# Another order for the 490 places of a two-layer transformer kernel's timetable

**Trace summary.** One profiled execution on the slowest core, in us unless ns is written; L12 is line 12 of the kernel. 1 busy time (PEld: TensorE's weight loads), 2 busy tenths in 40 slices (PEclk: granted clock), 3 DMA queues, 4 the chain that ended last, 5 costly groups with the idle time before them and its releaser, 6 DMA issues.

```text
span 202.9 us, 5301 instructions; the slowest of 8 cores (201.5 to 202.9 us)
## 1 busy us (share of the span) xinstructions
PE 190.0 (94%) x1840; PEld 159.9 (79%) x1840; DVE 164.2 (81%) x583; ACT 144.9 (71%) x400; POOL 81.4 (40%) x110
## 2 busy tenths in 40 slices
PE   7878999999999989899998999999999999999990
PEld 6667897898679977657685876978666999999990
DVE  1579999878999579989999799898881697858853
ACT  3476667747697315999769899979989498755730
POOL 3089205682342533420001200925214647958841
PEclk9999999999999999999999999999999999999997
DMA  5998001989906942003000000350405700681000
GB/s 111 199 205 174 2 5 21 118 141 264 183 15 135 176 139 88 0 0 116 5 2 0 3 0 0 94 182 2 155 6 146 271 2 3 90 283 46 5 27 26
DMA packets 11259, 17.44 MB, mean 86 GB/s; under 512 B 1632, under 2 KB 8416, under 8 KB 11232
## 3 DMA queue, kind: packets, MB, share of 16 engines
q1 hardware_dynamic: 11232, 17.10, 35.6%
HBM read 16.27 MB, written 0.82 MB: 84 GB/s over the span
## 4 chain that ended last, share of the span: by engine, by line
PE 52%; DVE 24%; issue 6%; POOL 6%; ACT 5%; DMA 3%; SPq 1%; POOLq 0%; DVEq 0%; ACTq 0%
PE outs L724 5%; DVE e L1142 5%; PE shared L739 5%; PE shared L605 4%; DVE e L1154 4%; DMA ident_x<-in_ident_x 3%; PE shared L607 3%; PE shared L606 3%; ACT e L1007 3%; PE scores L796 3%; PE turned L706 3%; PE scores L682 2%; PE shared L764 2%; PE outs L831 2%; PE turned L812 2%
## 5 line engine op out<-in xcount | busy, mean ns | idle before, releaser
L1007 ACT ACTIVATE e<-e,neg_max 128x256 f32<-128x256 f32 x64 | 31.7, 507 | 0.5 <-DVE neg_max L1142 0.5
L970 ACT ACTIVATE pT<-turned 128x512 f32<-128x512 f32 (+1 forms) x48 | 26.0, 594 | 3.8 <-PE turned L812 3.2
L1368 POOL TENSOR_TENSOR h_lo<-pT,h_hi 128x256 fp32r<-128x256 f32 x31 | 22.4, 741 | 8.2 <-ACT h_hi L1046 7.8
L1142 DVE CUSTOM_DVE_ANT_0 e<-scores,bias 128x256 f32<-128x256 f32 x64 | 23.3, 420 | 2.2 <-PE scores L796 1.9
L605 PE MATMUL shared<-xT_hi,w_hi 128*128 128x256 f32 x64 | 20.0, 312 | 2.0 <-ACT kT L953 1.5
L1154 DVE TENSOR_SCALAR e<-e,inv_sum 128x256 f32<-128x256 f32 x64 | 19.8, 352 | 1.1
L1348 POOL TENSOR_TENSOR rstd<-var_eps,minus_half 128x1 f32<-128x1 f32 (+1 forms) x12 | 7.1, 597 | 31.8 <-DVE var_eps L1177 31.7
L796 PE MATMUL scores<-kT,qT 64*128 64x256 f32 x128 | 18.2, 401 | 1.0 <-DVE neg_max L1142 1.0
L1343 POOL TENSOR_TENSOR experts_lo<-raw,experts_hi 128x384 fp32r<-128x384 f32 x9 | 9.0, 1029 | 24.3 <-ACT experts_hi L939 24.3
L606 PE MATMUL shared<-xT_lo,w_hi 128*128 128x256 f32 x64 | 18.0, 282 | 0.0
L607 PE MATMUL shared<-xT_hi,w_lo 128*128 128x256 f32 x64 | 18.0, 282 | 0.0
(11 more groups left out here) (216 smaller groups left out, 564.5 us busy)
## 6 DMA issues: line engine op xcount, KB each, us to landing
bias<-line_scratch SPq DMA_DIRECT2D x16, 192.0 KB, 6.5
raw<-in_w_qkv SPq DMA_DIRECT2D x10, 256.0 KB, 8.6
v<-comb_scratch SPq DMA_DIRECT2D x4, 512.0 KB, 7.7
qT<-comb_scratch SPq DMA_DIRECT2D x4, 512.0 KB, 9.5
raw<-in_experts SPq DMA_DIRECT2D x3, 576.0 KB, 3.7
raw<-in_experts SPq DMA_DIRECT2D x2, 768.0 KB, 4.7
w_out<-in_w_out SPq DMA_DIRECT2D x2, 512.0 KB, 4.9
raw<-in_w_qkv SPq DMA_DIRECT2D x4, 128.0 KB, 5.0
```

The source lines that it names most:

```text
L970: act.activation(pT[0:rows, b, part], turned[0:rows, part], ACT.Copy).then_inc(ready.sem, 1)
L1007: ins = act.activation(part, part, ACT.Exp, bias=neg_max[:, b, c:c + 1], scale=-1.0, accum_out=prob_sum[:, b, c:c + 1])
L1142: dve.tensor_tensor_reduce(e[:, b, c * SEQ:(c + 1) * SEQ], scores[:, par, qt * SEQ:(qt + 1) * SEQ], bias[:, half * HALF + 2 * pair + par, ...
L1368: pool.tensor_tensor(h_lo[:, g % RING, :], h[:, g % 3 * SEQ:(g % 3 + 1) * SEQ], h_hi[:, g % RING, :].bitcast(F32), ALU.subtract).then_inc( ...
```

**Starting point.**

- time, median of 3 runs: 206.86 us (206.46 to 207.37)
- span of the profiled execution, slowest core: 202.9 us (all cores: 201.5 to 202.9); its own device time is not recorded beside it
- mean granted TensorE clock by core: 0.993 to 1.000
- TensorE busy: 190.0 us (94%), 1840 matmuls
- VectorE busy: 164.2 us (81%)
- ScalarE busy: 144.9 us (71%)
- GpSimd busy: 81.4 us (40%)
- chain that ended last: TensorE 52%, VectorE 24%, issue 6%, GpSimd 6%, ScalarE 5%, DMA 3%

**Task.**

```python
x = layernorm(x + attn0(rmsnorm(x) * gamma))  # 16 heads of 64, windows of 64 keys + 16 memory keys, causal
x = layernorm(x + ffn0(x))   # fp4 block quantisation (blocks of 16) of x, weights and hidden; silu(gate) * up, width 352
x = layernorm(x + attn1(x))  # 16 heads of 64, full 256 x 256 scores + T5 relative bias
x = layernorm(x + moe(x))    # sigmoid router, top 8 of 16 experts of width 128, + one shared expert
```

**Change tried.** The numbers in TIMETABLE are changed, for nearly every kind of step; the steps, their instructions, their buffers' sizes and the rules for waits stay. Waits count a semaphore's steps in the order of the list, so some of the counts and the buffer numbers follow the new order. The diff, cut to the kinds of the first 160 places and to those of layer 1's attention:

```diff
 TIMETABLE = {
-    "rms": (0, 7),
-    "scale": (1, 13),
-    "mem": (11, 34),
-    "turn0": (4, 21),
-    "w0": (2, 3, 5, 6, 8, 17, 18, 22),
-    "qk0": (12, 14, 15, 16, 29, 30, 31, 32, 43, 44, 45, 46, 55, 62, 66, 78),
-    "v0": (19, 36, 67, 69, 100, 101, 104, 128),
-    "S0": (20, 27, 41, 51, 61, 70, 102, 108),
+    "rms": (0, 8),
+    "scale": (1, 16),
+    "mem": (9, 10),
+    "turn0": (5, 24),
+    "w0": (2, 3, 4, 6, 7, 17, 19, 33),
+    "qk0": (13, 14, 15, 18, 27, 30, 31, 32, 38, 40, 43, 45, 61, 63, 64, 81),
+    "v0": (21, 22, 68, 69, 100, 101, 104, 129),
+    "S0": (23, 29, 42, 50, 60, 71, 102, 110),
...
-    "qx": (92, 93, 94, 95, 96, 97, 98, 99, 163, 164, 165, 166, 167, 172, 175, 176),
+    "qx": (91, 92, 93, 94, 96, 97, 98, 99, 163, 164, 168, 169, 170, 172, 174, 178),
     "xq": (103, 187),
-    "gate": (107, 111, 191, 192),
-    "upper": (112, 113, 194, 195),
-    "qh": (114, 117, 120, 134, 136, 138, 140, 142, 143, 144, 116, 119, 121, 135, 137, 139, 141, 145, 146, 147, 196,
-         198, 200, 202, 209, 211, 214, 216, 219, 221, 197, 199, 201, 203, 210, 212, 215, 222, 224, 229),
+    "gate": (109, 111, 189, 191),
+    "upper": (112, 113, 193, 194),
+    "qh": (115, 118, 126, 127, 134, 135, 138, 140, 143, 144, 117, 121, 128, 130, 131, 139, 141, 146, 147, 148, 195,
+         198, 200, 204, 206, 212, 214, 217, 219, 223, 197, 199, 203, 205, 207, 213, 215, 221, 224, 226),
...
-    "warm": (9, 10, 24, 25, 82, 89, 109, 110, 115, 133, 158, 159, 168, 169, 206, 207),
+    "warm": (11, 12, 20, 26, 85, 86, 105, 107, 119, 142, 155, 161, 165, 185, 201, 208),
...
-    "w1": (118, 149, 150, 181, 182, 204),
+    "w1": (114, 132, 156, 166, 167, 196),
...
-    "qk1": (170, 171, 174, 177, 188, 223, 232, 233, 252, 255, 256, 265, 267, 280, 308, 309),
-    "v1": (179, 180, 220, 240, 286, 287, 311, 321),
-    "S1": (173, 178, 184, 193, 225, 236, 243, 251, 259, 263, 271, 282, 292, 301, 316, 326),
-    "E1": (185, 186, 205, 218, 234, 244, 250, 258, 264, 269, 270, 285, 297, 314, 315, 325),
-    "D1": (183, 190, 217, 231, 235, 248, 249, 261, 266, 273, 274, 291, 299, 317, 319, 330),
-    "T1": (189, 213, 226, 238, 241, 254, 257, 268, 281, 290, 295, 310, 313, 322, 327, 331),
-    "V1": (208, 227, 228, 245, 246, 260, 262, 272, 298, 300, 318, 320, 328, 329, 335, 336),
+    "qk1": (171, 173, 176, 177, 209, 222, 232, 233, 252, 255, 256, 268, 270, 279, 308, 309),
+    "v1": (180, 184, 220, 241, 287, 288, 313, 321),
+    "S1": (175, 179, 186, 192, 225, 234, 244, 251, 259, 264, 271, 282, 294, 305, 314, 323),
+    "E1": (181, 183, 202, 210, 235, 239, 248, 258, 261, 269, 276, 278, 299, 310, 315, 325),
+    "D1": (182, 190, 218, 229, 236, 249, 253, 260, 266, 275, 281, 291, 304, 318, 319, 329),
+    "T1": (188, 211, 227, 238, 242, 254, 257, 265, 280, 292, 297, 307, 312, 322, 326, 330),
+    "V1": (216, 228, 230, 246, 250, 262, 263, 273, 300, 302, 316, 317, 327, 328, 333, 334),
...
```

More of the change, by code:

```diff
@@ L151 @@
 TIMETABLE = {
-    "rms": (0, 7),
-    "scale": (1, 13),
-    "mem": (11, 34),
[16 rows of a table removed]
-    "gate": (107, 111, 191, 192),
-    "upper": (112, 113, 194, 195),
-    "qh": (114, 117, 120, 134, 136, 138, 140, 142, 143, 144, 116, 119, 121, 135, 137, 139, 141, 145, 146, 147, 196,
-         198, 200, 202, 209, 211, 214, 216, 219, 221, 197, 199, 201, 203, 210, 212, 215, 222, 224, 229),
-    "hT": (151, 153, 230, 237),
-    "down": (155, 239),
-    "warm": (9, 10, 24, 25, 82, 89, 109, 110, 115, 133, 158, 159, 168, 169, 206, 207),
-    "norm_ffn0": (156, 242),
-    "line": (57,),
[13 rows of a table removed]
[L193 to L198, removed]
[8 rows of a table removed]
+    "rms": (0, 8),
+    "scale": (1, 16),
+    "mem": (9, 10),
[16 rows of a table added]
+    "gate": (109, 111, 189, 191),
+    "upper": (112, 113, 193, 194),
+    "qh": (115, 118, 126, 127, 134, 135, 138, 140, 143, 144, 117, 121, 128, 130, 131, 139, 141, 146, 147, 148, 195,
+         198, 200, 204, 206, 212, 214, 217, 219, 223, 197, 199, 203, 205, 207, 213, 215, 221, 224, 226),
+    "hT": (150, 152, 231, 237),
+    "down": (153, 240),
+    "warm": (11, 12, 20, 26, 85, 86, 105, 107, 119, 142, 155, 161, 165, 185, 201, 208),
+    "norm_ffn0": (154, 243),
+    "line": (56,),
[13 rows of a table added]
+    "gates": (298, 358),
+    "route": (295, 301, 303, 311, 363, 364, 366, 367),
+    "combT": (320, 386),
+    "up": (335, 341, 347, 348, 351, 355, 357, 365, 374, 375, 379, 381, 389, 392, 399, 403, 406, 408, 412, 418, 424,
+         425, 432, 433, 435, 442, 443, 452, 453, 460, 466, 473, 476, 484),
+    "mix": (338, 343, 350, 352, 359, 361, 362, 368, 378, 380, 385, 388, 396, 401, 402, 405, 407, 415, 417, 419,
[8 rows of a table added]
 }
```

**Forecast.** The prediction took TensorE to bound the kernel, 190.0 us busy in 202.9 us. Gains of 0.5 us at the start and 0.8 us in the middle, together 1.3 us, gave 206.9 - 1.3 = 205.6 us, range 202.8 to 209.0 us.

**After the run.** The edit cost 4.6% of the run time.

| | before | new order |
|---|---|---|
| time, median | 207.12 us (4 runs) | 216.48 us (216.03 to 216.89, 4 runs) |
| ratio, 95% interval | | 1.0464 (1.0423 to 1.0506) |
| span of the profiled execution, slowest core | 202.9 us | 215.1 us (216.89 us device time) |
| TensorE busy | 190.0 us | 193.8 us |
| VectorE busy, 583 instructions in both | 164.2 us | 174.6 us |

The kernel is slower by 9.4 us. A second set of runs of both orders gave 1.0536 (1.0501 to 1.057). The most telling row of the table is VectorE: the same 583 instructions took 10.4 us longer. TensorE's idle time grew with it, from 12.9 to 21.3 us of the span.

A forecast was written before the change was run, and what follows sets the result against it.

The forecast's parts named there:

- TensorE bounds the kernel: Whole kernel: TensorE is busy 190.0 us of a 202.9 us span, so only its idle time, about 13 us, can move.
- the sum of work stays: Whole kernel: the change keeps every instruction, so only some 3 to 4 us of TensorE's idle time remain to be won.
- The start: Value chunk, near 11 us: w0 goes ahead of rms on GpSimd, so w_lo starts sooner; a gain of 0.5 us.
- The middle: Near 80 us: w1 steps go ahead of the last qx steps, xq starts up to 2.4 us sooner; 0.8 us counted.
- The way to a slower kernel: 80 to 150 us: VectorE's new interleaving causes seven TensorE waits of 0.45 us, giving 208.8 us; chance of over 0.5% slower 0.27.
- first term: The gain of 0.5 us at the start, from w_lo of the value chunk no longer waiting behind the second rms.
- closing chain: After 190 us: roughly 5 us of TensorE's idle time, whose order is nearly untouched, so no gain was counted.

**Why the prediction was wrong.**

The prediction was 205.6 us with a range of 202.8 to 209.0 us; the kernel took 216.48 us, 9.4 us more than before.

The main cause is that the new order lets GpSimd's long subtractions (the low parts of layer 1's weights and of the experts', 1.0 to 1.3 us each) start just ahead of VectorE instructions that work from SBUF to SBUF, above all layer norms and divisions. Such a VectorE instruction then ends only when the GpSimd one has ended: layer norms of 0.34 us took up to 1.31 us and divisions of 0.35 us up to 1.09 us. VectorE's 583 instructions took 174.6 us in place of 164.2. Summed over the instructions that took over 0.1 us more than in the order of before, VectorE lost 10.4 to 11.1 us per core, 8.2 us of it beside these subtractions.

Two interventions in the new order show it. With the subtractions cut into four pieces, the same work in more instructions (GpSimd was busy 94.9 us in place of 83.0), the time fell from 217.35 to 210.87 us, and VectorE's loss from about 11 us to between 4.9 and 6.1 us. With 16 columns in place of 512 or 384, the new order took 206.46 us and the order of before 204.29 us, 2.2 us apart. The Trainium skill states this in "SBUF — State Buffer", section "Who interferes with whom": VectorE and GpSimd share one pair of SBUF ports, and where an instruction of each needs it, the one that is issued first keeps it for its whole length. The trace agrees: w_lo ran from 77.75 us for 1.26 us, the layer norm beside it began at 77.82 us, and its pair was done after 1.53 us in place of 0.60.

Step by step:

- "TensorE bounds the kernel" and a sum that only moves TensorE's idle time, from about 13 us down by 1.3 us. This is the step that failed. It took the durations of all instructions as fixed ("the sum of work stays"), and counted only what the order does to waits. The order also sets which instructions run side by side, and VectorE's 10.4 us of added busy time came with that. TensorE's idle time rose to 21.3 us. In the new order the chain that ended last has 48% VectorE and 24% TensorE, where it had 24% and 52%.
- The start, a gain of 0.5 us from computing the first low part of the value weights ahead of the second rms on GpSimd. The low part did start 0.7 us earlier (10.62 against 11.36 us, median of the cores). But the sum of squares beside it was held up, 1.09 against 0.29 us, then GpSimd's rms waited for it and both memory copies came ahead of the next low parts, which started 1.3 and 1.1 us later. By the first layer norm the loss was 3.1 us between the first traces of the two orders. It was 1.6 us between the two orders with 16 columns, whose start is unchanged and which ran in one set, so about half of the 3.1 us may be a difference between executions. Two GpSimd divisions of layer 0 on the way, held up by a VectorE instruction with two SBUF inputs, took 2.48 us in place of 1.38, and TensorE waited 1.12 us for them. The sign of the term was wrong. How much of it reaches the end is open: with the first 91 places put back to the order of before the ratio was 1.0475 (1.0424 to 1.0526), not to be told from that of the whole new order (1.0464 and 1.0536 in two sets of runs).
- The middle, a gain of 0.8 us from computing two low parts ahead of the second sequence's last quantisation steps. The wait in front of xq did go: it started 0.08 us after its input, where it had stood 2.4 us behind low parts. But the low parts now met two layer norms (0.93 and 0.97 us longer) and a scaling step of the quantisation (0.51 us longer), on the way to layer 1's input and to xq itself. In place of a gain of 0.8 us there are 2.4 us of longer VectorE instructions at these three alone.
- The way to a slower kernel that the prediction named was new TensorE waits of 0.45 us between 80 and 150 us, seven of them, ending at 208.8 us. It had the direction, but not the place, the kind or the size. Between 107 and 161 us the loss grew by 2.9 us, mostly from divisions and one pair of layer norms beside the experts' low parts (0.2 to 0.74 us each on the slowest core); 5.8 us had been lost before 80 us.
- The trace of before had one such row, in the stretch that the prediction read for its first term: a scaling at 11.73 us, 1.52 us for two instructions that take 0.52 us in the new order, beside a low part that began at 11.65 us and took 1.28 us.

```profile
11.73 1.52 DVE L1084 TENSOR_SCALAR x_in<-ident_x,rms_scale 128x128 f32<-128x128 f32 x2 [0.91 <-POOL rms_scale L1314]
```

The prediction did not use it. It was the one long meeting in the order of before (1.0 us of that kernel's 1.2), and it gave the price of each new one.

- One reading was too wide, without bearing on the sum: TensorE is without a gap from 180 to 190 us, but from 190 us to the end it was busy 8.0 of 13 us, as the 5 us for the closing chain in the same paragraph say.

What stays open is the last 4.2 us between the order of before and the new one with pieces (206.69 against 210.87 us). VectorE's instructions in it are still 4.9 to 6.1 us longer in sum, 3.5 us of that beside the pieces and the rest beside GpSimd work that was not cut, mostly at the start and in layer 0. Between the two orders with 16 columns, where VectorE loses at most 0.5 us beside layer 1's subtractions, 2.2 us remain, and how they split between the start and new waits was not shown. TensorE's clock is a small part: in the profile of the new order four of eight cores have 3.4 us at half clock (1.2 GHz) between 70 and 90 us; on the slowest one it fell at 71.7 us, and TensorE had been busy 3.26 of the 4.70 us before that. On the other four cores the span was 212.7 to 213.8 us, against 213.3 to 215.1 us. By the medians of these two groups it may cost about 1.5 us, an estimate.

**What to carry to other kernels.**

When only the order changes, durations are still not fixed: list which VectorE instructions are of a kind that GpSimd holds up (here tensor_scalar from SBUF to SBUF, and those with two SBUF inputs), and which GpSimd instructions can start beside them. A ready w_lo that stood in GpSimd's queue directly behind the rstd or rms that VectorE waited for started 0.07 us ahead of VectorE, on all eight cores and in both orders, and cost VectorE nearly its own length. In views of waits this hardly shows, since the held-up instruction counts as busy: compare the shortest, median and longest duration of a line. Where long GpSimd work can't be kept away from a critical VectorE instruction, try cutting it into pieces: here four pieces cost GpSimd 12 us more of busy time and gave the kernel 6.5 us back.

**What the runs showed of the hardware.**

- The held-up instruction does its own work only after the other's end. In all traces of kernels with whole subtractions, layer norms that began beside a w_lo or experts_lo ended 0.08 to 0.09 us after it, and divisions 0.15 us after it, where at least 0.5 us of it was still to run. A w_lo of 16 columns (0.22 us) that started 0.07 us before a layer norm cost it nothing: it took 0.34 to 0.35 us (in the new order at 73 to 77 us, all eight cores).
- The blocking goes both ways. In the new order a w_lo that normally takes 1.27 us took 1.64 us beside a VectorE tensor_tensor with two SBUF inputs that had started 0.01 us earlier, and held up the next tensor_scalar in its turn (0.34 to 1.41 us):

```profile
67.30 0.52 DVE L248 TENSOR_TENSOR ffn_hidden<-ffn_hidden,ffn_power 128x352 f32<-128x352 f32 x1
67.31 1.64 POOL L1331 TENSOR_TENSOR w_lo<-raw,w_hi 128x512 fp32r<-128x512 f32 x1 [2.88 <-ACT w_hi L928]
67.74 1.41 DVE L246 TENSOR_SCALAR ffn_power<-ffn_power 128x352 f32<-128x352 f32 x1
```

- Small instructions can pay too: a tensor_scalar of 16 columns took 0.68 us where it takes 0.17 us alone. It ended 0.03 us after the w_lo beside it.
- Not every VectorE instruction with its tensors in SBUF was held up. Beside w_lo or experts_lo, the layer norm's statistics kept their 0.29 us, the reduction over blocks that opens the quantisation (L234, 128x256) its 0.42 us, and the reciprocal of the row sums its 0.16 us.
- VectorE instructions whose tensor comes from PSUM were not held up: bias and row maximum (scores from PSUM, bias from SBUF) kept 0.42 us beside experts_lo. The same section of the Trainium skill's "SBUF — State Buffer" says that a VectorE instruction with at most one SBUF input, outside the modes that use both ports, does not contend; this row agrees.
- A GpSimd subtraction costs about 0.39 us for 96 columns and 1.00 us for 384, 0.46 us for 128 and 1.28 us for 512, so that four pieces cost about 1.4 to 1.6 times the whole.
